# Attention's context copied out of PSUM by VectorE in place of ScalarE, in a two-layer vision kernel

## The chip, the cores and the metric

The kernel runs on one core of one Trainium2 chip, as a single program of 9,529 recorded instructions. The metric is the device time of one execution in microseconds (us), taken as the median over several runs; less is better. Engines are named as in the profile: PE is TensorE's matmul, PEld its weight load, DVE is VectorE, ACT is ScalarE, POOL is GpSimd, SP the engine that issues most DMAs.

## The reference, cut to what matters

The model takes four images of 16 x 16 tokens with 192 channels and applies two blocks. Block 0 is a selective scan followed by attention, a dense MLP and a mixture of four dense experts. Block 1 is attention again, and then a feed-forward in which each token goes to one of 16 experts. The attention of both blocks, which is what the change touches, is

```
scores = einsum('bqhd,bkhd->bhqk', q, k) / sqrt(16)
attn   = softmax(scores, axis=-1)
ctx    = einsum('bhqk,bkhd->bqhd', attn, v)
x      = x + ctx @ out_w.T + out_b
```

with 12 heads of 16 channels over the 256 tokens of one image.

## The kernel before, in words

The whole program is five instruction streams, one for each engine, written out by hand and tied together with semaphores. Each engine runs its own stream strictly in the order written, so the order of the calls inside each engine's loop is the schedule.

**Attention is run twice** (`st` is 0 and 1), once for each block. One stage works through 12 groups: four images times three groups of four heads. All data is fp32. Every engine has its own function `attention` with a loop over the group number `c`, and its own helper functions, which often bear the same name on several engines. I call the pass of a loop with `c` counted from the stage's beginning "step 0" to "step 11". What is done for group `c`:

- TensorE's `scores(c)` (L1453) writes the scores of four heads into PSUM banks 0 to 3. VectorE's `maximum(c)` (L995) takes the negated row maximum of the 128 x 2048 scores. TensorE's `fold(c)` (L1461) transposes it into bank 0, and VectorE's `less_maximum(c)` (L1001) adds it to the spare rows of the queries, which raises the semaphore `s_q2`.
- TensorE's `turned_scores(c)` (L1476) computes the scores again, transposed, with the maximum already taken off, into banks 4 to 7. ScalarE's `exponentials(c)` (L749) turns them into `pT` in SBUF with two instructions.
- TensorE's `values(c)` (L1487) multiplies `pT` by the values, which carry a column of ones, into bank 6, and raises `s_pv`. Bank 6 is also one of the four that the next `turned_scores` overwrites, so the result has to be copied away first.
- **`context(c)`** (L735), on ScalarE, is that copy: 128 x 256 fp32 from bank 6 to the SBUF tile `ctxu`. It waits for `s_pv` and, through `s_ctx`, for the buffer to come free; it raises `s_ctxu`.
- VectorE's `divisor(c)` (L1007) spreads the row of softmax sums over the partitions (a stream shuffle into `den`), ScalarE's `divide_one(c)` (L740, L742) makes the reciprocal with a logarithm and an exponential, and GpSimd's `divide(c)` (L512) multiplies `ctxu` by it into `ctxn`. For the last group of the first stage VectorE makes the reciprocal itself (L1010).
- After every third group TensorE's `project(it)` (L1497) applies the output projection to a whole image, and VectorE's `add_image` (L1015) adds it to the residual. In the second stage VectorE also starts the next layer norm there: statistics in `add_image`, and `norm_out` (L841) in the step after.

The loops interleave several groups. In step `c`, TensorE runs `turned_scores(c)`, `scores(c + 2)`, `pair(c + 4)` (the query and key projection, L1430), `values(c)`, `fold(c + 2)`; then, in some steps only, the transposes of the second half (step 1), the value projections `token_values` (steps 0, 3 and 5), or `project` (steps 4, 7 and 10). `turned_scores(c + 1)` first waits for `s_ctxu` of group `c`. In step `c` ScalarE runs `exponentials(c)`, `divide_one(c - 1)`, `pair(c + 4)` (a copy out of PSUM, L718), `context(c)`, and what a stage has besides; in step 10 the call `early()` puts two more copies (L552) ahead of the context's. After the first stage ScalarE goes on with the GELUs (L696). In step `c` VectorE runs

```
if c > first:   divisor(c - 1)
if c + 2 < end: maximum(c + 2); less_maximum(c + 2)
...
if c % HT == 1 and c - HT > first: add_image(c // HT - 1)
if normed is not None and c % HT == 2 and c - HT > first + 1:
    norm_out(6, c // HT - 1 - st * NB, tiles(dst), tiles(normed))
```

and after the loop `divisor(end - 1)` and the last `add_image`. `HT` is 3, and `normed` is given in the second stage alone, so `norm_out` stands in steps 5, 8 and 11 of that stage.

Around the end of a stage TensorE also runs matmuls on the identity that nobody reads (`fill_in`, L1255). After the second stage come the router's logits (L1414, L1415), more such matmuls, the sorting of tokens by expert, and the loop over 23 tiles of sorted tokens.

Of the kernel before, what the change touches and what calls it, by code (L numbers as in the profile page):

```python
# [21 lines left out]
SEQ = IMG * IMG  # L22
# [38 lines left out]
def program(nc, d, out):  # L61

    es = ExitStack()
    with es:
# [31 lines left out]
        ps = es.enter_context(nc.psum_tensor("ps", [P, 8, 512], F32))  # L96
# [31 lines left out]
        s_ctxu, s_ctx, s_ao, s_attn = sem("s_ctxu"), sem("s_ctx"), sem("s_ao"), sem("s_attn")  # L128
# [15 lines left out]
        def up_to(eng, s, v):  # L144

            if not isinstance(v, int) or v > 0:
                eng.wait_ge(s, v)
# [396 lines left out]
        def _(act):  # L544
# [165 lines left out]
            def attention(st, early, ending):  # L710
                def pair(c, bank=5):

                    act.wait_ge(s_qkp, c + 2 if c == first + 2 else c + 1)
                    up_to(act, s_t, c - QK + 1)
                    if c == first:
                        act.wait_ge(s_wB, 5 * 16)
                    at = SEQ if c == first + 3 else 0
                    act.activation(qkT[:, c % QK, :], ps[:, bank, at:at + SEQ], ACT.Identity,  # L718
                                   bias=qkb[:, st, c % HT:c % HT + 1]).then_inc(s_qk, 1)
                    if c == first:  # L720
                        if st == 0:
                            act.wait_ge(s_kinit, 1)
                        act.activation(kT[:, c % QK, :], ps[:, bank, SEQ:2 * SEQ], ACT.Identity,
                                       bias=qkb[:, st, HT:HT + 1]).then_inc(s_kfirst, 1)

                def values(q):
                    act.wait_ge(s_v, 4 * st + q + 1)
                    act.copy(vaug[:, 2 * q:2 * q + 2, :, 0:HD],
                             ps[:, V_BANK[q], 0:2 * C].rearrange("p (a h e) -> p a h e", a=2, h=HEADS)).then_inc(s_vaug, 1)

                def context(c):

                    act.wait_ge(s_pv, c + 1)
                    up_to(act, s_ctx, c - 1)
                    act.copy(ctxu[:, c % 2, :], ps[:, 6, 0:SEQ]).then_inc(s_ctxu, 1)  # L735

                def divide_one(c):

                    act.wait_ge(s_den, c + 1)
                    act.activation(den[:, c % 2, :], den[:, c % 2, :], ACT.Ln).then_inc(s_lnden, 1)  # L740
                    act.wait_ge(s_lnden, c + 1 - st)
                    act.activation(den[:, c % 2, :], den[:, c % 2, :], ACT.Exp, scale=-1.0).then_inc(s_rden, 1)  # L742

                def exponentials(c):

                    act.wait_ge(s_t, c + 1)
                    up_to(act, s_pv, c - 1)
                    for two in range(2):
                        act.activation(pT[:, c % 2, 2 * two:2 * two + 2, :], ps[:, 4 + 2 * two:6 + 2 * two, :], ACT.Exp,  # L749
                                       scale=HD ** -0.5).then_inc(s_p, 1)  # L750

                first, end = st * GROUPS, (st + 1) * GROUPS
                evac_image(1 + 3 * st, 0, 0, None if st else col_ln1)
                if st == 0:
                    for t in (2, 3):
                        twice_normed(t)
                pair(first, 4)
                evac_image(1 + 3 * st, 1, 6, None if st else col_ln1)
                pair(first + 1, 5)
                if st == 0:  # L760
                    for t in range(NT // 2, NT):
                        twice_normed(t)
                pair(first + 2, 4)
                pair(first + 3, 4)
                if st:
                    values(0)
                for c in range(first, end):
                    exponentials(c)
                    if c > first:
                        divide_one(c - 1)  # L770
                    if c == end - 2:
                        early()
                    if c + QK < end:
                        pair(c + QK)
                    context(c)
                    if c == end - 1:
                        ending()
                    if c - first == SECOND:
                        evac_T(1 + 3 * st, None if st else col_ln1, parts=[2], second=1)
                    if st == 1 and c - first in V_TURN:  # L780
                        values(V_TURN[c - first])
                if st:
                    divide_one(end - 1)
# [40 lines left out]
        def _(dve):  # L824
# [154 lines left out]
            def attention(st, src, dst, normed=None, late=None):  # L979

                if st == 0:
                    dve.wait_ge(s_const, 7)
                    dve.wait_ge(s_wB, 5 * 16)

                def values(q):
                    dve.wait_ge(s_v, 4 * st + q + 1)
                    bias = vb[:].rearrange("p (o h e) -> p o h e", o=1, h=HEADS).broadcast_to([P, 2, HEADS, HD])
                    dve.tensor_tensor(vaug[:, 2 * q:2 * q + 2, :, 0:HD],
                                      ps[:, V_BANK[q], 0:2 * C].rearrange("p (a h e) -> p a h e", a=2, h=HEADS), bias,
                                      ALU.add).then_inc(s_vaug, 1)  # L990

                def maximum(c):
                    dve.wait_ge(s_s, c + 1)
                    up_to(dve, s_fold, c - 1)
                    dve.tensor_reduce(nmx[:, c % 2].rearrange("p q (h e) -> p h q e", e=32)[:, :, :, HD],  # L995
                                      ps[:, 0:4, :].rearrange("p h (q k) -> p h q k", q=2), AX.X, ALU.max, negate=True).then_inc(s_mx, 1)

                def less_maximum(c):

                    dve.wait_ge(s_fold, c + 1)  # L1000
                    dve.tensor_tensor(qkT[:, c % QK, :], qkT[:, c % QK, :], ps[:, 0, 0:SEQ], ALU.add).then_inc(s_q2, 1)  # L1001

                def divisor(c):

                    dve.wait_ge(s_ctxu, c + 1)
                    up_to(dve, s_ctx, c - 1)
                    dve.stream_shuffle(den[:, c % 2, :], ctxu[:, c % 2, :], [HD] * 32).then_inc(s_den, 1)  # L1007
                    if c == GROUPS - 1:
                        dve.wait_ge(s_den, c + 1)
                        dve.reciprocal(den[:, c % 2, :], den[:, c % 2, :]).then_inc(s_rden, 1)  # L1010

                def add_image(it):
                    dve.wait_ge(s_ao, it + 1)
                    b = it - st * NB
                    dve.tensor_tensor(dst[:, 2 * b:2 * b + 2, :], src[:, 2 * b:2 * b + 2, :],  # L1015
                                      ps[:, projected_in(it), 0:2 * C].rearrange("p (a c) -> p a c", a=2), ALU.add).then_inc(s_attn, 1)
                    if normed is not None:
                        dve.wait_ge(s_attn, it + 1)
                        norm_stats(6, b, tiles(dst), 1e-5)

                first, end = st * GROUPS, (st + 1) * GROUPS
                maximum(first)
                less_maximum(first)
                if st == 0:
                    values(0)
                late()
                maximum(first + 1)
                less_maximum(first + 1)
                for c in range(first, end):
                    if c > first:  # L1030
                        divisor(c - 1)
                    if c + 2 < end:
                        maximum(c + 2)
                        less_maximum(c + 2)
                    if c - first == SECOND:
                        evac_T(1 + 3 * st, None if st else col_ln1, bank=2)
                    if st == 0 and c - first in V_TURN:
                        values(V_TURN[c - first])
                    if c % HT == 1 and c - HT > first:
                        add_image(c // HT - 1)  # L1040
                    if normed is not None and c % HT == 2 and c - HT > first + 1:
                        norm_out(6, c // HT - 1 - st * NB, tiles(dst), tiles(normed))
                divisor(end - 1)
                add_image(end // HT - 1)
                if normed is not None:
                    norm_out(6, NB - 1, tiles(dst), tiles(normed))
# [816 lines left out]
```

## Time and profile before

| what | us |
|---|---|
| median of 3 runs | 693.89 |
| lowest and highest run | 693.10 and 694.08 |
| the profiled execution's own time | 695.77 |
| its span, first to last instruction | 693.8 |

| engine | busy us | share of the span |
|---|---|---|
| PE | 606.9 | 87% |
| DVE | 387.3 | 56% |
| PEld | 377.0 | 54% |
| ACT | 279.9 | 40% |
| POOL | 226.1 | 33% |

The busy time of an engine is a sum over stages that have different limits, and TensorE's matmuls are pipelined, so the 87% does not by itself say what would shorten the time. The trace also gives the order of all instructions with what each engine waited for, and a chain of work, followed back from the last instruction to whatever released each step. The first attention stage lies roughly between 265 and 365 us of the span, the second between 535 and 614 us. The granted clock of TensorE has two levels, 1.00 (2.4 GHz) and 0.50 (1.2 GHz); its mean over the span is 0.952.

### The profile page before, as it was taken

What the parts mean: (1) busy time and instruction counts of PE and PEld (TensorE: products, weight loads), DVE (VectorE), ACT (ScalarE), POOL (GpSimd) and SP (SyncE); (2) the same over time, 40 slices, a digit from 0 to 9 for tenths busy, and PEclk for the clock granted to TensorE, in tenths of its full rate; (3) what the DMA queues carried; (4) which work ended last, traced back from release to release, by engine and by line L of the source; (5) the groups of instructions that cost most, each with busy time, mean ns of one, the idle gap of its engine ahead of it and who ended that gap; (6) DMA issues with size and microseconds to landing.
All of it is one profiled execution on the core that took longest, in us unless ns stands there. A gap on an engine that the chain in (4) does not pass through costs nothing.

```text
span 693.8 us, 9529 instructions
## 1 busy us (share of the span) xinstructions
PE 606.9 (87%) x3461; PEld 377.0 (54%) x3462; DVE 387.3 (56%) x614; ACT 279.9 (40%) x476; POOL 226.1 (33%) x179
## 2 busy tenths in 40 slices
PE   5985887896988877998899989999999899789995
PEld 2361322332322256666548557676678566479894
DVE  4567998998999977555323411110115556522563
ACT  3575664664633314555641241203132455620110
POOL 2133896896986624011101000000001011114354
PEclk9995999998999999899999999999999999988998
DMA  6020010020020000231059501010000000002453
GB/s 199 0 51 19 11 43 15 11 55 4 11 58 0 0 1 11 76 119 47 1 162 291 190 0 69 1 68 1 0 1 9 11 13 14 1 1 100 134 164 88
DMA packets 21000, 35.66 MB, mean 51 GB/s; under 512 B 5736, under 2 KB 15486, under 8 KB 20654
## 3 DMA queue, kind: packets, MB, share of 16 engines
q1 hardware_dynamic: 19342, 31.26, 15.8%
q0 software_dynamic: 1616, 3.84, 1.5%
q8 instruction: 27, 0.44, 0.3%
q14 instruction: 15, 0.12, 0.1%
HBM read 25.08 MB, written 8.37 MB: 48 GB/s over the span
## 4 chain that ended last, share of the span: by engine, by line
PE 58%; DVE 15%; issue 12%; ACT 8%; POOL 5%; DMA 2%; DVEq 0%; POOLq 0%; ACTq 0%
PE ps L1574 11%; PE ps L1555 8%; PE ps L1558 4%; DVE ps L914 4%; PE ps L1476 4%; PE ps L1255 3%; DVE nmx L995 3%; PE ps L1487 3%; ACT pT L749 3%; PE ps L1430 2%; PE ps L1497 2%; POOL hC L476 2%; PE ps L1715 2%; PE ps L1353 2%; PE ps L1734 2%
## 5 line engine op out<-in xcount | busy, mean ns | idle before, releaser
L476 POOL TENSOR_TENSOR hC<-hst,Crep 128x1024 f32<-128x1024 f32 x47 | 111.0, 2363 | 55.1 <-DVE hst L917 51.4
L917 DVE TENSOR_TENSOR_SCAN hst<-dA,ps 128x1024 f32<-128x1024 f32 x48 | 109.8, 2287 | 14.8 <-ACT dA L640 10.7
L1353 PE MATMUL ps<-hC,gsum 128*96 128x512 f32 x192 | 101.9, 615 | 1.7 <-POOL hC L476 1.5
L463 POOL TENSOR_TENSOR rstd<-vare,neghalf 128x2 f32<-128x2 f32 (+1 forms) x24 | 18.9, 787 | 215.0 <-DVE vare L836 215.0
L640 ACT ACTIVATE dA<-ps,negA 128x510 f32<-128x510 f32 x96 | 65.7, 684 | 56.6 <-PE ps L1331 40.8
L696 ACT ACTIVATE hid<-ps,hb 128x512 f32<-128x512 f32 x60 | 36.7, 686 | 103.4 <-PE ps L1558 103.4
L995 DVE TENSOR_REDUCE nmx<-ps 128x8 f32<-128x2048 f32 x24 | 55.0, 2293 | 29.6 <-PE ps L1453 25.8
L1107 DVE SCALAR_TENSOR_TENSOR xres<-ps,comb,xres 128x192 f32<-128x192 f32 x32 | 11.9, 413 | 96.5 <-PE ps L1574 96.5
L749 ACT ACTIVATE pT<-ps 128x1024 f32<-128x1024 f32 x48 | 46.5, 1021 | 45.9 <-PE ps L1476 45.9
L1574 PEld LDWEIGHTS ps<-ew,hid 128*128 128x128 f32 x384 | 62.3, 190 | 3.2 <-ACT hid L696 2.3
L1574 PE MATMUL ps<-ew,hid 128*128 128x192 f32 x384 | 63.8, 327 | 0.0
L914 DVE TENSOR_TENSOR ps<-ps,Brep 128x1024 f32<-128x1024 f32 x48 | 58.1, 1210 | 4.7 <-PE ps L1344 4.7
L512 POOL TENSOR_TENSOR ctxn<-ctxu,den 128x256 f32<-128x256 f32 x24 | 17.5, 728 | 123.1 <-ACT den L742 119.9
L1331 PE MATMUL ps<-d_stk,sel 96*128 96x512 bf16 x96 | 39.3, 410 | 15.1 <-ACT dA L640 14.9
L1331 PEld LDWEIGHTS ps<-d_stk,sel 96*128 96x128 bf16 x96 | 9.3, 97 | 75.6 <-ACT dA L640 59.1
L1555 PE MATMUL ps<-xT,ew 128*128 128x512 f32 x96 | 46.3, 624 | 2.1 <-ACT hid L696 2.1
L1353 PEld LDWEIGHTS ps<-hC,gsum 128*96 128x96 f32 x192 | 32.9, 173 | 23.7 <-issue 8.5
L1344 PE MATMUL ps<-u_stk,sel 96*128 96x512 bf16 x96 | 31.4, 412 | 9.5 <-DVE hst L917 9.5
L1255 PEld LDWEIGHTS ps<-ident 128*128 128x128 f32 x298 | 37.5, 205 | 2.4 <-issue 2.4
L1255 PE MATMUL ps<-ident 128*128 128x128 f32 x298 | 38.3, 289 | 0.0
L1430 PE MATMUL ps<-xT,w_qk 128*128 128x256 f32 x104 | 29.5, 415 | 4.8 <-ACT pT L749 3.5
L1487 PE MATMUL ps<-pT,vaug 128*32 128x256 f32 x384 | 25.8, 386 | 8.9 <-ACT pT L749 8.9
(234 smaller groups left out, 939.4 us busy)
## 6 DMA issues: line engine op xcount, KB each, us to landing
fw<-in_fw SPq DMA_DIRECT2D x2, 2688.0 KB, 20.7
ew<-in_ew SPq DMA_DIRECT2D x8, 576.0 KB, 3.9
sorted_rows<-in_blank_rows SPq DMA_DIRECT2D x1, 4427.5 KB, 37.1
d_stk<-d_parts SPq DMA_DIRECT2D x36, 64.0 KB, 2.0
u_stk<-u_parts SPq DMA_DIRECT2D x36, 64.0 KB, 2.0
xr<-sorted_rows SPq DMA_DIRECT2D x23, 96.5 KB, 2.0
xs<-sorted_rows SPq DMA_DIRECT2D x23, 96.0 KB, 2.0
kT<-qkT SPq DMA_DIRECT2D x88, 16.0 KB, 1.8
```

The costliest lines, as they stand in the source:

```text
L476: pool.tensor_tensor(in_scan_order(hC[:, i % NH], k), as_scanned(hst[:, i % NH], k), as_scanned(Crep[:, k % 2], k), ALU.mult).then_inc(s_h ...
L640: act.activation(dA[:, i % 2, 2 * hf:2 * hf + 2, 1:SEQ], ps[:, 2, :].rearrange("p (b t) -> p b t", t=SEQ)[:, :, 1:SEQ], ACT.Exp, scale=neg ...
L749: act.activation(pT[:, c % 2, 2 * two:2 * two + 2, :], ps[:, 4 + 2 * two:6 + 2 * two, :], ACT.Exp, scale=HD ** -0.5).then_inc(s_p, 1)
L914: dve.tensor_tensor(pair, pair, Brep[:, k % 2], ALU.mult).then_inc(s_mul, 1)
L917: dve.tensor_tensor_scan(hst[:, i % NH], dA[:, i % 2].rearrange("p b t -> p (b t)"), pair, 0.0, ALU.mult, ALU.add).then_inc(s_scan, 1)
L995: dve.tensor_reduce(nmx[:, c % 2].rearrange("p q (h e) -> p h q e", e=32)[:, :, :, HD], ps[:, 0:4, :].rearrange("p h (q k) -> p h q k", q= ...
L1255: pe.matmul(ps[:, bank, 0:P], ident[:], ident[:], start=True, stop=True)
L1331: pe.matmul(ps[:, 2, :], sel[:, g % QG, :], rhs[:, 2 * hf:2 * hf + 2], start=True, stop=True).then_inc(s_rep_d, 1)
L1353: pe.matmul(ps[0:DI, hf, :], gsum[:, i % NG, :], hC[:, i % NH, hf * HALF:(hf + 1) * HALF], start=False, stop=(i == NBLK - 1), skip_group_c ...
L1487: ins = pe.matmul(ps[r:r + 32, 6, 0:SEQ], vaug[:, 2 * b + kt, 4 * p + h, :], pT[:, c % 2, h, kt * SEQ:(kt + 1) * SEQ], start=(kt == 0), st ...
L1555: pe.matmul(ps[:, j % 4, :], a1[:, j % MH, :], xT[:, j % 2, j // MH * HALF:(j // MH + 1) * HALF], start=True, stop=False)
L1574: ins = pe.matmul(dst, hid[:, m, t * P:(t + 1) * P], a2[:, m, :], start=(m == 0), stop=(m == MH - 1))
```

## The change

ScalarE's `context` is taken away, with its call, and VectorE gets a function of the same name with the same two waits and the same semaphore. It is called in step `c` between `maximum(c + 2)` and `less_maximum(c + 2)`. VectorE's reciprocal for the last group of the first stage gets one more wait, for the reciprocals of all earlier groups.

```diff
                 # ScalarE
-                def context(c):
-
-                    act.wait_ge(s_pv, c + 1)
-                    up_to(act, s_ctx, c - 1)
-                    act.copy(ctxu[:, c % 2, :], ps[:, 6, 0:SEQ]).then_inc(s_ctxu, 1)
-
...
                     if c + QK < end:
                         pair(c + QK)
-                    context(c)
                     if c == end - 1:
                         ending()
...
                 # VectorE
+                def context(c):
+
+                    dve.wait_ge(s_pv, c + 1)
+                    up_to(dve, s_ctx, c - 1)
+                    dve.tensor_copy(ctxu[:, c % 2, :], ps[:, 6, 0:SEQ]).then_inc(s_ctxu, 1)
+
                 def divisor(c):
 
...
                     if c == GROUPS - 1:
                         dve.wait_ge(s_den, c + 1)
+                        dve.wait_ge(s_rden, c)
                         dve.reciprocal(den[:, c % 2, :], den[:, c % 2, :]).then_inc(s_rden, 1)
...
                         divisor(c - 1)
                     if c + 2 < end:
                         maximum(c + 2)
+                    context(c)
+                    if c + 2 < end:
                         less_maximum(c + 2)
```

## Rows read from the trace of the kernel before

**Rows 1.** The page: shares of the chain that ended last, by engine.
```profile
PE 58%; DVE 15%; issue 12%; ACT 8%; POOL 5%; DMA 2%; DVEq 0%; POOLq 0%; ACTq 0%
```

**Rows 2.** Busy time of each engine in the two attention stages, PE clock, DMA share, GB/s.
```profile
265.00:365.00 100.00, 90.18 (x804) 57.66 (x802) 48.41 (x72) 52.77 (x93) 14.39 (x22) 0.97 0.26 76
...
540.00:612.00 72.00, 63.21 (x680) 43.52 (x681) 39.17 (x70) 40.49 (x72) 10.82 (x15) 0.98 0.03 9
```

**Rows 3.** The copy's own line: durations in ns, and what its engine waited for.
```profile
L735 ACT COPY ctxu<-ps x24: 372/372/384, 283.6 to 609.1; 128x256 f32<-128x256 f32 x24
...
  PE ps L1487: 7.7, 22
```

**Rows 4.** The chain of waits in order of time: start, us, what.
```profile
319.19 0.38 ACT ctxu L735
...
347.67 0.38 ACT ctxu L735
...
609.07 0.38 ACT ctxu L735
```

**Rows 5.** Timeline of step 6, first stage: start, us, instruction, idle before and releaser.
```profile
316.78 2.29 DVE L995 TENSOR_REDUCE nmx<-ps 128x8 f32<-128x2048 f32 x1 [1.05 <-PE ps L1453]
...
319.60 0.42 DVE L1001 TENSOR_TENSOR qkT<-qkT,ps 128x256 f32<-128x256 f32 x1 [0.53 <-PE ps L1461]
...
319.70 1.15 PE L1476 MATMUL ps<-qkT,kT 32*128 32x256 f32 x16
...
320.64 1.07 PE L1453 MATMUL ps<-kT,qkT 32*128 32x256 f32 x16
```

**Rows 6.** Timeline of step 8, first stage.
```profile
328.51 2.29 DVE L995 TENSOR_REDUCE nmx<-ps 128x8 f32<-128x2048 f32 x1 [1.05 <-PE ps L1453]
...
330.78 0.37 ACT L735 COPY ctxu<-ps 128x256 f32<-128x256 f32 x1 [0.44 <-PE ps L1487]
...
331.30 1.15 PE L1476 MATMUL ps<-qkT,kT 32*128 32x256 f32 x16
```

**Rows 7.** Timeline of step 7, first stage, which has a projection.
```profile
324.18 0.37 ACT L735 COPY ctxu<-ps 128x256 f32<-128x256 f32 x1 [0.22 <-PE ps L1487]
...
326.44 1.15 PE L1476 MATMUL ps<-qkT,kT 32*128 32x256 f32 x16
```

**Rows 8.** Copies out of PSUM that VectorE already makes: count, durations in ns.
```profile
L857 DVE COPY xT<-ps x4: 691/692/692, 11.4 to 618.9; 128x512 f32<-128x512 f32 x4
...
L1206 DVE COPY xsT<-ps x23: 407/409/421, 643.4 to 681.2; 96x256 f32<-96x256 f32 x23
```

**Rows 9.** Timeline of step 11, second stage, and the projection behind it.
```profile
607.28 0.67 DVE L841 TENSOR_SCALAR trows<-trows,mv,rstd 128x192 f32<-128x192 f32 x2 [0.43 <-POOL rstd L463]
...
609.48 0.44 DVE L1007 STREAM_SHUFFLE den<-ctxu 128x256 f32<-128x256 f32 x1
...
611.68 2.22 PE L1497 MATMUL ps<-w_o,ctxn 128*128 128x192 f32 x12 [0.24 <-POOL ctxn L512]
```

**Rows 10.** Timeline of step 8, second stage: VectorE instructions that follow each other without a wait.
```profile
593.92 0.66 DVE L841 TENSOR_SCALAR trows<-trows,mv,rstd 128x192 f32<-128x192 f32 x2
...
594.51 0.43 DVE L1007 STREAM_SHUFFLE den<-ctxu 128x256 f32<-128x256 f32 x1
```

**Rows 11.** Timeline behind the first stage: GELUs, and the matmuls that need them.
```profile
349.36 2.52 ACT L696 ACTIVATE hid<-ps,hb 128x512 f32<-128x512 f32 x4
...
353.22 1.88 PE L1555 MATMUL ps<-xT,w 128*128 128x512 f32 x4
```

**Rows 12.** Busy time and granted clock in short stretches, columns as in rows 2.
```profile
604.00:608.00 4.00, 1.94 (x25) 1.29 (x28) 2.62 (x10) 2.06 (x3) 0.70 (x1) 1.00 0.00 0
...
619.00:621.00 2.00, 1.57 (x11) 1.41 (x9) 0.63 (x1) 1.70 (x2) 0.00 (x0) 0.72 0.00 0
```

**Rows 13.** The chain of waits behind the second stage: the router's logits at two clocks.
```profile
617.52 0.22 PE ps L1414 x2
...
620.68 0.43 PE ps L1414 x2
```

## The prediction

> **What bounds the kernel now.** I read first the page's chain that ended last, then the two stages by engine, then the copy itself, and last the timeline of single steps.
>
> The chain goes through TensorE for 58% of the span and through ScalarE for 8% [rows 1]. In the two attention stages, where the change lies, TensorE is busy for 90.18 of 100 us and 63.21 of 72, while ScalarE has 52.77 and 40.49 and VectorE 48.41 and 39.17 [rows 2]. So a stage gets shorter only where TensorE waits for less. ScalarE has time to spare, and taking work off it gives nothing by itself; VectorE has room for the work, and what counts is when each instruction gets its turn.
>
> The copy takes 372 ns, 24 times, 8.9 us in all, and ScalarE is always waiting for it: 22 times it sat idle until TensorE's values arrived [rows 3]. It is on the chain only here and there, as in the rows at 319.19, 347.67 and 609.07 [rows 4]. The timeline shows three kinds of step:
>
> - In step 6 the copy starts at 319.19 [rows 4] and ends at 319.56, and the turned scores start at 319.70 [rows 5]. Nothing else holds TensorE there: the copy is the last thing to arrive. The signal takes 0.14 us.
> - In step 8 the copy ends at 331.15, and with the same 0.14 TensorE could go at 331.29; it goes at 331.30 [rows 6], behind the fold. Copy and fold arrive together, with 0.01 us to spare.
> - In step 7 the copy ends at 324.55, and the turned scores start at 326.44 [rows 7], since a projection lies between: 1.9 us to spare.
>
> Going through all steps, step 6 of each stage is of the first kind, steps 2, 8 and 9 of each stage are of the second, and the rest are of the third (transposes, value projections or a projection stand in between, with 0.6 us or more to spare), but for step 11, which ends the stage.
>
> **The change part by part.** *ScalarE loses 24 copies.* What stood behind the copy on ScalarE waits for TensorE anyway, so it doesn't start earlier, except the GELUs behind the first stage. Four of them run from 349.36 to 351.88 and could begin earlier; the matmuls behind the projection start at 353.22, held by the projection and not by them [rows 11]. Gain: 0. The cover is 1.3 us wide, and GELUs only move away from its edge.
>
> *VectorE's price for one copy.* It already makes such copies: 692 ns for 128 x 512 and 407 to 421 for 96 x 256 out of PSUM [rows 8]. I take 0.42 us, the form with the same number of elements, against ScalarE's 0.37 [rows 3]: 0.05 us more. As the lower end I take 0.035 more (407 ns).
>
> The Trainium skill, "VectorE: DVE Perf Modes", section "The TRN2 errata", speaks against such a move: its table gives a copy from PSUM 120 cycles and one per element on VectorE at 0.96 GHz, and 172 and one per element on ScalarE at 1.2 GHz, by which 256 elements are an estimated 392 against 357 ns. That is 35 ns for the move where the rows give 49, and the eight steps below would come to some 0.1 us less; the sum goes by the rows.
>
> *The two steps of the first kind.* The values arrive when they did, VectorE is free (the maximum ended at 316.78 + 2.29 = 319.07, [rows 5]), and the copy ends 0.05 later. 2 x 0.05 = 0.10 us.
>
> *The six of the second kind.* In step 8 the maximum ends at 328.51 + 2.29 = 330.80, and ScalarE's copy began at 330.78 [rows 6]. So VectorE's copy begins between 330.78 (VectorE begins an instruction up to 0.07 before the one ahead of it has ended, see below) and 330.83, and ends between 331.20 and 331.25 where it ended at 331.15. With 0.01 to spare that is 0.04 to 0.09, say 0.10, for each. I take 0.06, near the lower end, as VectorE's own instructions overlap where no wait parts them. 6 x 0.06 = 0.36 us.
>
> *The fold's addition, now behind the copy.* In step 6 it starts at 319.60 behind the fold; the copy would end at 319.61. VectorE sat idle there for 0.53 us [rows 5], and the 0.42 fit in. A delay of a few hundredths costs nothing: the scores that wait for it start at 320.64, when the addition had been done since 320.02, and TensorE is at the turned scores meanwhile [rows 5]. Without that cover of 0.6 us each delay would count in full.
>
> *The new wait of the reciprocal* is for work that ScalarE ended before the values of step 11 were there; nothing stands behind it but the last image's addition, which needs the reciprocal anyway. 0.
>
> *The end of the first stage.* The copy at 347.67 is on the chain [rows 4], with the divisor next. 0.05 us.
>
> *The end of the second stage* is the largest term. In step 11 VectorE ran the two `norm_out` instructions of the previous image at 607.28, while it waited for the copy, and the divisor at 609.48 [rows 9]. Now the copy stands in VectorE's own stream ahead of `norm_out`, and waits for the last values. So `norm_out` can't start before the copy at 609.07 [rows 4], and the divisor queues behind both. The pair of `norm_out` takes 0.59 from its start to the start of a shuffle behind it (593.92 to 594.51), though its record is 0.66 long [rows 10]: an overlap of 0.07. With the same overlap the copy takes 0.35 and the pair 0.59, and the shuffle starts at 609.07 + 0.35 + 0.59 = 610.01 instead of 609.48. That is 0.53 us; without any overlap 0.42 + 0.66 + 0.03 make 610.18, or 0.70. The chain goes on from the shuffle through ScalarE and GpSimd to the projection at 611.68, where TensorE had been idle for 0.24 [rows 9], so the delay counts in full. The lower end is 0.05, if the pair were somehow covered; the order of the stream excludes that.
>
> *No DMA moves*: no transfer is issued by the copy, and SP and GpSimd wait on nothing that comes later by more than these hundredths.
>
> *Sum*: 0.10 + 0.36 + 0.05 + 0.53 = 1.04 us; from the bounds 0.8 to 1.5. Set against the profiled execution's 695.77 us (span 693.8 and 1.97 around it) that is 696.8. The median of the runs shown is 693.89, 1.88 below the profiled execution, and the same sum makes it 694.9 us, 0.15% more.
>
> **The rivals.** *The clock comes down earlier (slower).* The granted clock is at 1.00 as the second stage ends and falls to 0.50 behind it: the mean is 0.72 in 619 to 621 [rows 12], so it fell at about 619.9. A logit piece takes 0.22 at the one level and 0.43 at the other [rows 13], so each us of TensorE's work that moves to the low level takes one more. TensorE's idle time ahead of the last projection grows from 0.24 to 0.77 us, and that is the point from which it decides: if this brings the fall ahead, then at most 6 us (613.9 to 619.9) are lost, at least nothing. I price it at 2.5 on top: 697.4. Against it, TensorE was busy for only 1.94 of the 4 us from 604, and the clock stayed at 1.00 [rows 12]. Chance 0.13.
>
> *The clock falls at another point of the work (no loss).* The last eight pieces of the router's logits run at 0.43 us [rows 13]. If work that comes one us later meets the low level elsewhere, where TensorE only idles, they take 0.22, and 8 x 0.21 = 1.7 us come back: 693.2. For it speaks that the fall came in the middle of narrow work; against it that nothing in one trace ties it to the work or parts it from it. Chance 0.15.
>
> *The copy costs no more on VectorE.* If the eight steps lose nothing, as when TensorE's start is set by the fold everywhere, only the end of the second stage is left: 693.89 + 0.5 = 694.4. Against it is step 6, where only the copy holds TensorE. Chance 0.10.
>
> **How the numbers follow.** The forecast has a chance of 0.62. A measurement of this kernel can tell about 0.2% from no change, 1.4 us here: 695.28 and 692.50 are the bounds. The forecast's own bounds (694.7 to 695.4), widened by a scatter of half a us as the runs show, put 0.20 of its 0.62 above 695.28. With the first rival slower is 0.33. The second rival's lower third is faster: 0.05. The rest, 0.62, is no change. The range takes in the second rival and the near side of the first: 692.9 to 696.8. It leaves out most of the first rival and the tail of the second, and some scatter, below 0.2 together.
>
> **What would show it.** In the trace after: 24 copies of 128 x 256 on VectorE at about 0.42 us, each between the maximum (L995) and the fold's addition (L1001); turned scores 0.05 to 0.10 later behind step 6 and steps 2, 8 and 9, and unmoved against the projection in step 7; in step 11 of the second stage the order copy, two `norm_out`, shuffle, with about 0.95 from the copy's start to the shuffle's where it was 0.41; idle of about 0.8 us ahead of the last projection. I am wrong if the copy is as quick as ScalarE's, if the shuffle doesn't come later, or if the granted clock falls earlier than the logits. A stage that is shorter than before would mean that ScalarE held something that I took for covered.

## The result, and the profile after

The changed kernel takes 701.79 us (median of its executions, 698.69 to 702.6) beside 693.5 us for the kernel before: ratio 1.0083, 95% interval 1.005 to 1.0115. Run again with more executions of each it was 1.0062, 1.0032 to 1.0092 (e2 below). It is slower, by some 0.6 to 0.8%, and the time lies above the predicted range. The profiled execution after took 701.85 us, with a span of 699.9.

The first view is the page's chain and the two stages by engine, moved with the work. They answer to [rows 1] and [rows 2]. The columns of the second view are as there: busy us and instructions of PE, PEld, DVE, ACT and POOL, then PE's granted clock, DMA share and GB/s.

```profile
PE 57%; DVE 15%; issue 13%; ACT 7%; POOL 5%; DMA 2%; SPq 0%; POOLq 0%; DVEq 0%; ACTq 0%
```
```profile
265.00:365.00 100.00, 88.45 (x802) 57.34 (x802) 54.71 (x90) 48.27 (x81) 15.54 (x23) 0.98 0.25 71
...
540.00:612.00 72.00, 61.39 (x658) 41.44 (x650) 45.37 (x80) 35.86 (x58) 9.72 (x14) 0.95 0.04 10
```

VectorE has the copies and ScalarE has lost them, as the change says. TensorE is still what the chain goes through. Nothing here shows 6 us. The copy's own line is next, the counterpart of [rows 3].

```profile
L1000 DVE COPY ctxu<-ps x24: 424/425/426, 285.0 to 613.8; 128x256 f32<-128x256 f32 x24
```

A copy takes 425 ns where it took 372 on ScalarE. What that does to a step is seen in the timelines of steps 6 and 8 of the first stage, the counterparts of [rows 5] and [rows 6].

```profile
320.68 0.42 DVE L1000 COPY ctxu<-ps 128x256 f32<-128x256 f32 x1
321.09 0.42 DVE L994 TENSOR_TENSOR qkT<-qkT,ps 128x256 f32<-128x256 f32 x1
321.25 1.15 PE L1478 MATMUL ps<-qkT,kT 32*128 32x256 f32 x16 [0.20 <-DVE ctxu L1000]
...
331.19 1.07 PE L1489 MATMUL ps<-pT,vaug 128*32 128x256 f32 x16 [1.19 <-ACT pT L743]
332.32 0.42 DVE L1000 COPY ctxu<-ps 128x256 f32<-128x256 f32 x1
332.90 1.15 PE L1478 MATMUL ps<-qkT,kT 32*128 32x256 f32 x16
```

In step 6 the turned scores start 0.15 us behind the end of the copy, and the row names the copy as their releaser. In step 8 they start 1.71 us behind the values (332.90 - 331.19); in the kernel before, 1.65 us lay between the same two instructions. Steps 2 and 9 show the same 1.71 against 1.65. The end of the second stage answers to [rows 9].

```profile
613.80 0.42 DVE L1000 COPY ctxu<-ps 128x256 f32<-128x256 f32 x1 [2.23 <-PE ps L1489]
614.14 0.66 DVE L834 TENSOR_SCALAR trows<-trows,mv,rstd 128x192 f32<-128x192 f32 x2
...
614.72 0.44 DVE L1006 STREAM_SHUFFLE den<-ctxu 128x256 f32<-128x256 f32 x1
...
616.91 1.41 PE L1499 MATMUL ps<-w_o,ctxn 128*128 128x192 f32 x7 [0.75 <-POOL ctxn L512]
```

The order is copy, two `norm_out`, shuffle; 0.92 us lie between the starts of copy and shuffle where it was 0.41, and TensorE idles for 0.75 us ahead of the projection where it was 0.24. All of this is about what the parts of the forecast's sum said. So most of the 6.1 us by which the profiled span grew must lie elsewhere, and the way to find them is to follow fixed landmarks through both traces. These are the own lines of the maxima and of the matmul that adds the MLP's bias (`mb`) behind the first stage, in the kernel before and then after.

```profile
L995 DVE TENSOR_REDUCE nmx<-ps x24: 2287/2294/2296, 270.6 to 595.6; 128x8 f32<-128x2048 f32 x24
...
L1616 PE MATMUL ps<-mb,ones_row x2: 321/373/425, 357.1 to 357.4; 1*128 1x192 f32 x2
```
```profile
L988 DVE TENSOR_REDUCE nmx<-ps x24: 2287/2294/2295, 272.1 to 600.3; 128x8 f32<-128x2048 f32 x24
...
L1618 PE MATMUL ps<-mb,ones_row x2: 321/373/425, 358.8 to 359.1; 1*128 1x192 f32 x2
```

- To the first maximum: 272.1 against 270.6, 1.5 us later, ahead of any changed instruction. The kernel before, run again (e1), has its first maximum at 272.0, so this part is no effect of the change.
- First maximum to bias matmul: 0.2 us longer.
- Bias matmul to the last maximum of the second stage, most of it dense experts: 241.5 us against 238.5, **3.0 us longer**.
- Last maximum to the projection: 0.6 us longer, the `norm_out` pair (0.51) and step 9 (0.06).
- Projection to the end: 83.0 against 82.2 us, 0.8 longer.

The 3.0 us have no counterpart in the forecast. Three stretches of that part show them, with the granted clock in the third column from the end: the kernel before, then after.

```profile
402.00:412.00 10.00, 8.51 (x31) 4.90 (x32) 0.77 (x6) 4.42 (x7) 0.00 (x0) 0.83 0.00 0
...
434.00:450.00 16.00, 16.00 (x64) 9.60 (x63) 2.22 (x4) 4.84 (x8) 0.00 (x0) 0.89 0.01 1
535.00:555.00 20.00, 16.21 (x174) 11.15 (x174) 11.27 (x19) 8.08 (x14) 1.42 (x2) 0.91 0.05 14
```
```profile
402.00:412.00 10.00, 7.90 (x23) 3.36 (x22) 1.23 (x8) 5.86 (x9) 0.00 (x0) 0.83 0.00 0
...
434.00:450.00 16.00, 16.00 (x47) 7.47 (x46) 2.32 (x5) 3.35 (x6) 0.00 (x0) 0.79 0.00 0
535.00:555.00 20.00, 15.98 (x134) 11.40 (x132) 11.25 (x17) 6.14 (x10) 0.69 (x1) 0.83 0.05 12
```

In the second stretch TensorE is busy for all 16 us in both kernels. Its clock is at 0.79 instead of 0.89: with levels of 1.00 and 0.50 (2.4 and 1.2 GHz), 0.10 less over 16 us is 1.6 us of full-speed work. (The counts of matmuls, 64 and 47, are not a measure of it: the work comes 1.8 us later, so the stretch holds other shapes.) The same eight matmuls of a dense expert, before and then after, show it directly:

```profile
439.41 5.16 PE L1555 MATMUL ps<-xT,ew 128*128 128x512 f32 x8
```
```profile
441.23 6.75 PE L1557 MATMUL ps<-xT,ew 128*128 128x512 f32 x8
```

They start 82.3 and 82.4 us behind the bias matmul and take 1.6 us longer. The third stretch gives 0.08 x 20 = 1.6 us too. It lies at the beginning of the second attention stage, whose first maximum is at 531.45 us before and at 534.85 after. From the bias matmul to that maximum the profile is 1.7 us longer, from there to the last maximum 1.3, of which the longer copies are some 0.2 (e12 has 0.16 there). Together the stretches make 3.2 us, where the landmarks show 3.0. So the bulk of the loss is the clock: about half of it in dense-expert work that the change doesn't touch, the other half in the second stage, under work that the change makes hardly longer.

The fall of the clock that two of the prediction's rivals were about hardly moved in this profile: behind the second stage it comes at 624.9 us (the mean clock is 0.95 in 624 to 625 and 0.50 in 625 to 626), 8.0 us behind the projection's start where it was 8.2, and again between the first eight pieces of the router's logits and the last eight.

### The profile page after: what moved, and what is told of

It reads as the page before. It is cut to its first block, busy times and chain, and to the rows that moved or that the text cites. A ratio compares the mean times of both kernels' runs of the same rounds, so it can differ in the third digit from the quotient of the medians.

```text
span 699.9 us, 9530 instructions
## 1 busy us (share of the span) xinstructions
PE 611.2 (87%) x3461; PEld 377.9 (54%) x3462; DVE 397.0 (57%) x638; ACT 271.3 (39%) x452; POOL 226.1 (32%) x179
## 4 chain that ended last, share of the span: by engine, by line
PE 57%; DVE 15%; issue 13%; ACT 7%; POOL 5%; DMA 2%; SPq 0%; POOLq 0%; DVEq 0%; ACTq 0%
PE ps L1576 11%; PE ps L1557 8%; PE ps L1560 4%; DVE ps L907 4%; PE ps L1478 4%; PE ps L1257 3%; DVE nmx L988 3%; PE ps L1489 3%; ACT pT L743 3%; PE ps L1432 2%; POOL hC L476 2%; PE ps L1499 2%; PE ps L1355 2%; PE ps L1717 2%; PE ps L1455 2%
## 5 line engine op out<-in xcount | busy, mean ns | idle before, releaser
L1557 PE MATMUL ps<-xT,ew 128*128 128x512 f32 x96 | 48.0, 643 | 2.1 <-ACT hid L696 2.1
```

Source lines behind the costliest of these rows:

```text
L1557: pe.matmul(ps[:, j % 4, :], a1[:, j % MH, :], xT[:, j % 2, j // MH * HALF:(j // MH + 1) * HALF], start=True, stop=False)
```

## The experiments

The theory after this result: the few tenths of a us by which the first stage is later put the dense experts elsewhere against the clock's changes. The rivals: the added wait; the `norm_out` queue; VectorE as the place of the copy (traffic on PSUM or a port); and mere chance. The theories bear letters in the texts written ahead of the runs; this one is H there, VectorE as the place is E. The table has what all runs gave. "Later" is by how much longer it takes, in that kernel's one profile, from the values of step 2 in the first stage to the bias matmul (62.99 us in the kernel before, 57.04 of them to the stage's last projection). "Dense" is bias matmul to last maximum in the same profile, which is the MLP and the dense experts (174.3 of 238.5 us in the kernel before) and most of the second attention stage. "Clock" is the mean granted clock over the executions that enter the ratio; the kernel before has 0.953 to 0.954 beside each.

| run | time over before | later, us | dense, us | clock |
|---|---|---|---|---|
| e1 before again | 0.9992 [0.9965, 1.002] | 0 | 238.5 | 0.953 |
| e2 changed again | 1.0062 [1.0032, 1.0092] | 0.28 | 239.2 | 0.948 |
| e3 wait alone | 1.0007 [0.9981, 1.0033] | 0 | 235.2 | 0.952 |
| e4 `norm_out` ahead of the copy | 1.0056 [1.0023, 1.0089] | 0.27 | 239.2 | 0.948 |
| e5 longer copy on ScalarE | 1.0033 [1.0002, 1.0064] | 0.27 | 238.7 | 0.952 |
| e6 shorter copy on VectorE | 1.0075 [1.0047, 1.0104] | 0, stage starts 0.2 later | 240.1 | 0.946 |
| e7 before, starts later | 1.002 [0.9989, 1.0052] | 0 | 238.5 | 0.955 |
| e8 changed, starts later | 1.0074 [1.0043, 1.0105] | 0.28 | 239.2 | 0.949 |
| e9 before and 0.2 us | 1.0053 [1.0032, 1.0074] | 0.23 | 241.2 | 0.948 |
| e10 changed and 3.1 us | 1.008 [1.0052, 1.0107] | 3.4 | 235.4 | 0.953 |
| e11 first stage alone | 1.0058 [1.0035, 1.0082] | 0.28 | 242.9 | 0.948 |
| e12 second stage alone | 1.001 [0.9987, 1.0032] | 0 | 235.4 | 0.954 |
| e13 shorter copy, undisturbed start | 1.0004 [0.9974, 1.0035] | 0 | 238.5 | 0.953 |
| e14 before, 0.1 us earlier | 0.9989 [0.9968, 1.001] | 0 | 235.0 | 0.954 |

### e1 and e2: both kernels again

No edit.

> The kernel before, unchanged, timed against itself. Theory A (the change costs about 1 us through the copy and the queue, and the other 5 us of the two profiles are the granted clock falling and rising at other points of the work, by chance of the execution): ratio 1.000, single executions scattered over some 5 us (689 to 695), and a profile whose low stretches of the clock begin at other points than in the first profile. Theory B (the clock's ups and downs are bound to the program): scatter below 1 us and low stretches where the first profile has them. Theory C (the move itself costs 6 us in the attention stages) says nothing here.

> The changed kernel, unchanged, timed again. Theory A: about 1 us slower than before (ratio 1.001 to 1.003), with executions scattered over 5 us, so that both kernels overlap. Theory B: again 5 to 8 us slower (1.007 to 1.012), low stretches of the clock where the first profile of it has them. Theory C: 5 to 8 us slower, and the two attention stages longer by 6 us at the full clock.

Measured: medians of 695.6 and 699.53 us beside 695.28. The difference is real and 4.3 us. But one and the same kernel before scatters from 689.2 to 698.7 us over 35 executions: what three executions within 1 us had shown was far too narrow. Neither theory comes out whole. The scatter is A's; the ratio of 1.0062 lies between A's and B's; and the low stretches of e1's profile lie behind the bias matmul where the first profile has them, as B said, while those of e2's profile do not.

The executions also part the loss in two. At an equal mean clock (0.947 to 0.949) seven executions of the changed kernel average 699.4 us and eleven of the kernel before 697.9: 1.5 us, which is near the forecast's sum. The rest of the 4.3 us goes with the clock: ten of twelve executions of the changed kernel have a mean clock below 0.950, and 11 of 35 of the kernel before.

### e3: the wait alone

```diff
                     if c == GROUPS - 1:
                         dve.wait_ge(s_den, c + 1)
+                        dve.wait_ge(s_rden, c)
```

> The kernel before with only the reciprocal's extra wait, which the trace shows to be met long before; the copy stays on ScalarE. Theory A: ratio 1.000 within 0.2%. Theory B: one more instruction in VectorE's stream is another program, and may shift it by several us either way at the same length of the attention stages. Theory C: 1.000.

Measured: 1.0007. The wait costs nothing; the rival falls.

### e4: the queue in front of the last divisor taken away

```diff
+                    if normed is not None and c == end - 1:
+                        norm_out(6, c // HT - 1 - st * NB, tiles(dst), tiles(normed))
                     context(c)
...
-                    if normed is not None and c % HT == 2 and c - HT > first + 1:
+                    if normed is not None and c % HT == 2 and c - HT > first + 1 and c < end - 1:
```

> The changed kernel, with the two norm_out instructions of step 11 of the second stage put ahead of the copy, where they ran before. Theory A: 0.53 us less than the changed kernel, the shuffle 0.41 to 0.45 us behind the copy's start where the changed kernel has 0.95. Theory B: the same in the trace, in the time hidden behind a shift of some us either way. Theory C: 0.5 us less, still 5 us or more above before.

The timeline of the changed kernel with this edit, step 11 of the second stage:

```profile
609.84 0.67 DVE L834 TENSOR_SCALAR trows<-trows,mv,rstd 128x192 f32<-128x192 f32 x2 [0.43 <-POOL rstd L463]
...
611.79 3.80 PE L1259 MATMUL ps<-ident 128*128 128x128 f32 x20
611.91 0.42 DVE L1000 COPY ctxu<-ps 128x256 f32<-128x256 f32 x1 [1.40 <-PE ps L1491]
612.38 0.44 DVE L1006 STREAM_SHUFFLE den<-ctxu 128x256 f32<-128x256 f32 x1
...
615.43 0.82 PE L1501 MATMUL ps<-w_o,ctxn 128*128 128x192 f32 x4
```

The shuffle comes 0.47 us behind the copy instead of 0.92, so the queue is gone. The time isn't: 1.0056. In this profile the 20 filler matmuls ahead of the projection take 3.80 us at a clock that is mostly low (0.62 in 612 to 615.4), where the profile after had 2.50 for them, and the projection starts when they are through: at 615.43, where e2's profile, with the queue, has 615.50. So here the clock covered the half us. The queue is not what the loss is made of; how much of half a us it costs in the mean, these intervals can't say.

### e5, e6 and e13: a slower copy on ScalarE, a shorter one on VectorE

```diff
+        # e5, to the kernel before; ctxu 64 columns wider
-                    act.copy(ctxu[:, c % 2, :], ps[:, 6, 0:SEQ])
+                    act.copy(ctxu[:, c % 2, :], ps[:, 6, 0:SEQ + 64])
+        # e6 and e13, to the changed kernel
-                    dve.tensor_copy(ctxu[:, c % 2, :], ps[:, 6, 0:SEQ])
+                    dve.tensor_copy(ctxu[:, c % 2, 0:SEQ - 56], ps[:, 6, 0:SEQ - 56])
```

> The kernel before with ScalarE's copy 320 columns wide where 256 are used, so that it takes some 0.42 to 0.43 us as VectorE's does; nothing moves. What is known by now: at an equal mean clock the changed kernel is about 1.5 us longer, and its mean clock is lower by 0.006, which goes with another 2.9 us. Theory D (the few hundredths by which each copy ends later are enough to let the clock fall more often): ratio 1.004 to 1.007 and a mean clock near 0.948. Theory E (what counts is that the copy stands on VectorE): ratio 1.000 to 1.002, mean clock near 0.954.

> The changed kernel with VectorE's copy only 200 columns wide (the last 56 of the 256 tokens of each image keep ones in place of their context), so that it takes about 0.36 us, as ScalarE's did. Theory D: ratio 1.000 to 1.003 and a mean clock near 0.954. Theory E: ratio 1.004 to 1.007, mean clock near 0.948.

> As the kernel with VectorE's shorter copy (200 of 256 columns, ones in the rest), but with the ones written behind GpSimd's other constants, where nobody waits for them: in the first such kernel they stood ahead of the first stage and delayed its start by some 0.2 us, as much as the unread matmul that cost 3.7 us. Theory H: VectorE's copies arrive when ScalarE's did, the first stage is as long as before (57.04 us from the values of step 2 to the last projection, where the changed kernel has 57.33), and the time is as with the change in the second stage alone: ratio 1.000 to 1.003, mean clock 0.951 to 0.955. Theory E (VectorE's place as such): ratio 1.005 to 1.008, mean clock 0.948.

The copies' own lines, of e5 and then of e13:

```profile
L735 ACT COPY ctxu<-ps x24: 425/426/437, 284.1 to 610.0; 128x320 f32<-128x320 f32 x24
```
```profile
L1000 DVE COPY ctxu<-ps x24: 366/367/368, 284.8 to 610.3; 128x200 f32<-128x200 f32 x24
```

In e5 ScalarE's copy is as long as VectorE's was, the step from values to turned scores is 1.71 us and the stage 0.27 longer, as with the change; the ratio is 1.0033, between no change and the change, and its interval reaches from hardly above 1 to past the changed kernel's 1.0062. Neither D nor E is met: the mean clock, 0.952, is hardly below the 0.953 beside it. In e6 the constant that fills the uncopied columns went first in GpSimd's list and held the start of the stage back by 0.2 us, so this run doesn't test what it was meant to: the stage's 57.04 us were 57.03, but it came later. e13 writes the constant last (VectorE's first shuffle waits for it), and there nothing is late: 57.04 us, ratio 1.0004. As a pair the two show the price of 0.2 us of lateness without any added matmul: 1.0075 against 1.0004, each beside the kernel before on its own chip. **The copy on VectorE, in the same place of its stream and with `norm_out` queued behind it, costs nothing that can be measured as long as it is no longer than ScalarE's.** That excludes the place as such. What is left of the difference between e13 and the changed kernel is the 53 ns of each copy; e5 alone doesn't settle what the same 53 ns cost on ScalarE.

### e7 and e8: the whole program starts later

```diff
+        sp.dma_start(ident[:], d["ident"]).then_inc(s_id, 16)
+        sp.wait_ge(s_id, 16)
```

> The kernel before, with its first load (the identity) waited for before anything else is loaded, which delays the whole program by about 2 us. Theory F (the clock's steps have a fixed place against the program's start, so that a program meets them at certain points of its work): beside the 2 us, the time changes by 2 to 4 us either way, and the mean clock by 0.004 or more. Theory G (the steps lie at random against the start): 2 us slower (ratio 1.003), mean clock as before, near 0.954.

> The changed kernel with the same delay at its start. Theory F: beside the 2 us, the distance to the kernel before (some 4.3 us) changes by 2 to 4 us. Theory G: the changed kernel's time and 2 us: ratio 1.009, mean clock near 0.948.

Measured: with a start some 1.9 us later the kernel before is at 1.002 and the changed one at 1.0074, as without it (0.9992 and 1.0062) within the intervals. A shift of everything changes nothing that intervals of some 2 us to either side can show, and theory F's 2 to 4 us are not seen; so nothing ties the clock's changes to the program's start. The Trainium skill, "TensorE: Matmul & The Clock Gate", section "What's actually happening", says so too: the gate's window is free-running, it isn't reset when a kernel starts, and so the point at which the clock changes varies from run to run. The scatter of the kernel before, 689 to 699 us, fits that.

### e9 and e10: lateness by itself, small and large

```diff
+            fill_in(1, 5)     # e9, to the kernel before; in e10 fill_in(14, 5), to the changed kernel
             hidden_blocks(0, w1, range(4, MH))
```

`fill_in` multiplies the identity by itself into a bank that nobody reads then.

> The kernel before with one more unread matmul (about 0.22 us of TensorE's work) behind the first attention stage; the copy stays on ScalarE. Theory H (the clock's steps don't move with the work, the start of the first stage brings the work into a fixed place against them, and 0.2 to 0.3 us more behind that point carry the dense experts into longer low stretches): from the matmul of the MLP's bias to the last maximum of the second stage 239.2 to 241.5 us, where four of the five profiles with the copy on ScalarE have 238.5 and the five of the changed kernel and its variants 239.2 to 241.5; ratio 1.002 to 1.005, mean clock 0.948 to 0.951. Theory E (it is the copy's place on VectorE): 238.5 us, ratio 1.0003, mean clock 0.954.

> The changed kernel with 14 unread matmuls (about 3.1 us) behind the first stage, which with the stage's own 0.3 us come to about the length of one of the low stretches that the rows show (3.4 us). Theory H: the dense experts stand against the clock's steps as in the kernel before again: 238.5 us to the last maximum, mean clock 0.951 to 0.954, and the time grows by less than the 3.1 us that were added, by 0.5 to 2.5. Theory E: 239.2 to 241.5 us as in the changed kernel, and 3.1 us on top of its time.

The same three stretches as above, of e9 and then of e10:

```profile
402.00:412.00 10.00, 7.91 (x22) 3.14 (x22) 1.22 (x8) 5.77 (x9) 0.00 (x0) 0.83 0.00 0
...
434.00:450.00 16.00, 16.00 (x47) 7.43 (x45) 2.46 (x5) 3.21 (x6) 0.00 (x0) 0.79 0.00 0
535.00:555.00 20.00, 15.98 (x134) 11.51 (x133) 10.96 (x16) 6.42 (x11) 0.70 (x1) 0.83 0.05 12
```
```profile
402.00:412.00 10.00, 7.90 (x30) 3.36 (x27) 1.23 (x8) 7.31 (x11) 0.00 (x0) 1.00 0.00 1
...
434.00:450.00 16.00, 16.00 (x67) 9.58 (x66) 2.40 (x5) 4.84 (x8) 0.00 (x0) 1.00 0.00 1
535.00:555.00 20.00, 16.07 (x174) 11.10 (x174) 12.15 (x21) 7.33 (x12) 1.43 (x2) 0.91 0.06 14
```

e9 is the run that decides. Its attention is that of the kernel before, instruction by instruction, and a filler matmul of 0.22 us behind the first stage makes it 0.53% slower: 3.7 us (0.0053 x 695.13) for 0.22. The three stretches have the clock of the changed kernel, though no copy was touched in either stage. Seven of its twelve executions have a mean clock below 0.950, and 2 of 24 of the kernel before beside it. In e10 3.1 us of work are added to the changed kernel. Its profile has no low clock in the first two stretches, and 235.4 us from bias matmul to last maximum, less than the 238.5 expected; its mean clock over six executions is 0.953 where the changed kernel has 0.948. Its ratio, 1.008, is 1.3 us above the changed kernel's 1.0062; with intervals of some 2 us to either side of both, that parts it neither from nothing nor from the full 3.1. So the profile and the mean clock say that the clock gives part of the 3.1 us back, and the times don't contradict it. It did not come out below the changed kernel.

### e11 and e12: the change in one stage at a time

```diff
+                    if st == 0:          # e11; st == 1 in e12
                         context(c)       # on VectorE, and on ScalarE in the other stage
```

> The change in the first stage alone; in the second the copy stays on ScalarE. Theory H: 0.3 us in the stage, and the longer way through the dense experts (239.2 to 241.5): ratio 1.002 to 1.005, mean clock 0.948 to 0.951. A plain sum of copies and queue: ratio 1.0004.

> The change in the second stage alone. Theory H: the dense experts as before (their way to the start of the second stage unchanged), about 0.2 us in the steps of the second stage and 0.53 from the queue behind the copy in its last step, and whatever the clock does to the end of that stage: ratio 1.001 to 1.003, mean clock 0.951 to 0.954. Theory E: about half of the changed kernel's loss, ratio 1.003.

Measured: the first stage alone has the loss, 1.0058, and the second alone, with the whole `norm_out` queue, has 1.001. That is 0.7 us (0.001 x 695.13), about the terms that the forecast had for the second stage, though its interval holds zero too. The 0.28 us of the first stage cost 4.0, more than H's 1.002 to 1.005, and the 242.9 us of its one profile are above the 239.2 to 241.5 that were expected.

### e14: the kernel before, made 0.1 us earlier

```diff
-            mlp_gelu(0, range(2, MH))
+            mlp_gelu(0, range(2, MH - 1))
...
-            mlp_gelu(0, range(MH, 2 * MH))
+            mlp_gelu(0, range(MH - 1, 2 * MH))
```

TensorE's wait for VectorE's half of the transposed rows moves one matmul back with it.

> The kernel before, with ScalarE's last copy of the MLP's input put ahead of one GELU, and TensorE waiting for VectorE's half of that input one matmul later, so that the MLP's second half begins about 0.1 us earlier; attention is untouched. Theory H: 0.1 us the other way moves the dense experts off a step of the clock; three single profiles with 235.3 us to the last maximum in place of 238.5 stand 0.15 to 0.25 us from the usual place on that side, so if 0.1 is enough: ratio 0.994 to 0.998 and a mean clock of 0.955 or more; if not, 0.9998. Without the clock: 0.9998.

The first matmuls of the MLP's second half, in the kernel before and then in e14:

```profile
358.01 3.67 PE L1555 MATMUL ps<-xT,w 128*128 128x512 f32 x8 [0.31 <-ACT xT L552]
```
```profile
360.39 3.70 PE L1557 MATMUL ps<-xT,w 128*128 128x512 f32 x8
```

Measured: 0.9989, with one inside the interval. The projection and the bias matmul lie as far apart as before (5.94 against 5.95 us); the edit acts behind the bias matmul. There these matmuls start 0.64 us behind it (359.75 in e14) where it was 0.90 (357.11): 0.26 us earlier, more than the 0.1 aimed at. The time is 0.8 us less, with an interval from 2.2 less to 0.7 more, and the mean clock 0.954 in both; none of the twelve executions is below 0.950, and 5 of 23 beside them are. So a quarter of a us earlier gains nothing that can be told from chance, where a quarter later costs 3.7 to 4.0. No version tried is measurably faster than the kernel before.

## Why the prediction was wrong, step by step

**The copy's price** was right: 0.42 us forecast, 0.424 to 0.426 measured, 53 ns more than on ScalarE. The Trainium skill, "VectorE: DVE Perf Modes", section "The TRN2 errata", has a table by which 392 against 357 ns are estimated; both are below the rows, and the difference is 35 instead of 53. The rows decide, and here the difference was the whole matter.

**The steps of the first and second kind, and the end of the first stage**: 0.05, 0.06 and 0.05 us forecast; measured 0.06 in each of steps 2, 6, 8 and 9, and 0.06 from the last values to the projection (4.63 to 4.69 us). One stage comes to 0.28 us by the forecast and by the trace (57.04 to 57.33).

**The end of the second stage**: 0.53 forecast, 0.51 measured, with the `norm_out` pair ahead of the shuffle as described.

**The reciprocal's wait**: nothing forecast, nothing found in e3.

**The step that failed is the sum.** Its terms were right as far as the traces show them, and it added these 1.04 us to the time of the kernel as if all that follows only moved: what a later start does to the clock of the work behind the first stage was put at nothing, without a reason. The runs showed 4.3 us (e2), some 1.5 of them at an equal clock and the rest through the clock. What follows the first stage is some 175 us of MLP and dense experts with hardly an idle moment (TensorE is busy for 175.77 of the 181 us from 359 in the kernel before), and its speed goes with the granted clock. Being 0.2 to 0.3 us later there, it met longer stretches at the low level: the eight profiles with such a delay (e6 counted, e10 not) have 238.7 to 242.9 us from bias matmul to last maximum, 240.3 in the mean, and the seven without have 235.0 to 238.5, 237.1 in the mean. That is 3.2 us for 0.28. Counted only to the first maximum of the second stage, the means are 176.0 and 172.9. e9 shows that lateness alone does it, e11 and e12 that it is that of the first stage, e13 that VectorE's copy costs nothing measurable where it isn't late. e5 doesn't fit in full (below).

**The rivals.** The copy does cost more on VectorE, 425 against 372 ns, so that rival falls. The other two had the clock, but at the wrong place. Both looked for its fall behind the second stage, where [rows 12] had shown one, and priced at most the lateness of the last projection. [Rows 2] had only the two attention stages; the dense experts between them were not looked at, since no edited instruction lies there. The second rival's doubt, that nothing in one trace ties the fall to the work or parts it from it, was the right question, asked of 8 logit pieces instead of 180 us.

**The range and the chances** took half a us as scatter and 0.2% as what can be told apart. With six to twelve executions of one kernel and 23 to 35 of the other the intervals were 0.2 to 0.35% to either side. The measured 701.79 and 699.53 us both lie above the range's 696.8.

**What stays open.** How the work comes to stand where it does against the clock isn't shown. In the four undelayed profiles that have a low stretch at 402 to 412 (the kernel before, e1, e7 and e13) it begins 47.7 to 47.8 us behind the bias matmul, although that matmul lies anywhere from 357.1 to 359.0; so there the work has come to a fixed place against the clock, whatever the start. It isn't the only place: three undelayed profiles (e3, e12, e14) have 1.00 in the first two stretches, as e10 has, and the least time for the dense part.

e5 should by this theory have cost as much as the change, and is at half of it. Its profile stands against the clock as the undelayed ones do: the low stretch begins 47.7 us behind the bias matmul, and the way to the first maximum of the second stage is 174.3 us as in the kernel before. So 0.27 us of delay did not bring the loss in that execution. Over the executions, those with a mean clock below 0.950 are 46 of 61 in e2, e4, e6, e8, e9 and e11, which are late, 26 of 111 in the kernel before beside all runs, and 5 of 11 in e5, in between. A delay thus changes how often the clock is low, not whether it is in every execution; whether e5's smaller loss is chance, the intervals can't say.

The 0.8 us of the profiled run behind the last projection need no cause of their own: from the projection to the end the seven undelayed profiles have 82.0 to 83.3 us and the eight delayed ones 80.7 to 83.0.

## What to carry to other kernels

Where a long run of TensorE work has nothing to wait for, look at its granted clock before trusting that a small delay ahead of it stays small: windows over it, in more than one execution, show it. A loss of several us from an edit worth a tenth of that is tested by adding the delay alone, as bare filler, to the kernel before. And an engine with time to spare is no reason to hand it an instruction on the path: 53 ns longer, four times and once more in a stage, is 0.28 us of lateness, and what that costs is set by what follows.

## What the hardware showed that was not expected

- 0.22 us of added matmuls made this kernel 3.7 us slower (e9). With 3.1 us on top of the change the mean clock was 0.953 instead of 0.948, and the time 1.3 us longer, with an interval that holds both nothing and the full 3.1 (e10).
- A copy of 128 x 200 out of PSUM takes 367 ns on VectorE and of 128 x 256 425; on ScalarE 128 x 256 takes 372 and 128 x 320 426. Both engines need about 1 ns for each further element here, or a little less on ScalarE (58 ns for 56, 54 for 64).
- One kernel, on one chip, has executions from 689.2 to 698.7 us, with mean granted clocks to match: 0.964 in the shortest, 0.949 in the longest.
